# A four-layer graph network on one core: groups of 8 slots in the attention layers, and the edge stage in turns of 4 items

## The chip, the cores and the metric

One core of one Trainium2 chip runs the whole program. The metric is the device time of one execution in microseconds. Before the change the median of 3 runs is 8930.57 us (8919.11 to 8931.34).

## The reference, cut to what matters

6250 nodes with 128 features, 100000 edges sorted by target node, four edge types. Four layers, each followed by a residual sum and a layer norm:

```python
# layer 0: attention per edge type and target, 4 heads x 5 score vectors
alpha = einsum(leaky_relu(scores), softmax(confounder_probs));  a = exp(alpha - segment_max(alpha, type*N + dst))
out = segment_sum(xj * (a / segment_sum(a)) * importance[type], dst) + x @ W[0] + bias
# layer 1: three GAT layers, 4 heads of 32
e = leaky_relu(alpha_s[src] + alpha_d[dst]);  ex = exp(e - segment_max(e, dst)[dst])
out = segment_sum(xs[src] * ex / (segment_sum(ex)[dst] + eps), dst) + bias
# layer 2: edge MLP and node MLP
h = relu(concat(x[src], edge_attr) @ w1a + b1a);  h = relu(h @ w1b + b1b);  h = h @ w1c + b1c
agg = segment_sum(h, dst) / max(count, 1);  out = relu(concat(x, agg) @ w2a + b2a) @ w2b + b2b
# layer 3: sums by source node, then one product
```

## The kernel before, in words

**Data layout.** A first part sorts the nodes by in-degree and deals them to 49 tiles of 128 (one node per partition). The edges of a tile stand in *slots*: slot s holds for each of the 128 nodes its s-th incoming edge. A tile has as many slots as its highest degree (`dmax`, L543). An *item* is S = 4 slots of one tile; a tile takes ceil(dmax / 4) items. The slots without these gaps form a second list. `trips` holds turn counts, computed on DVE (L571 to L573): turns of U = 8 items, turns of RING x SLOTS = 32 slots (`turns_of_batches`), and one for layer 3.

**Attention of layer 0** (`attention`, L856): 28 turns of two batches of B = 4 items. Per batch DVE forms the scores, scales the gathered rows (L1128) and the carried sum (L1142), and PE adds them up. In the scores `zt` holds for each of the 16 slots 4 types x 20 values, and L1075 takes the maximum over the types with one reduction. POOL gathers 16 times a batch (L977). ACT runs the exponentials in `exps` (L990), copies the batch's slot records into a window of 16 (`win`, L1000 to L1005), and then stores the finished sums with `keep` (L1008). SP stores item records and window, fetches the records of the batch after next and the four own rows (L928 to L947).

**The three GAT layers** (`gat`, L1633): 25 turns of NB = RING = 2 batches of 16 slots. Each batch has one buffer `ring[b]` for 16 gathered rows per partition and one record buffer `fl[q]`. POOL gathers a batch with 16 indirect DMAs (L1757), when its records are there and `used[b]` says that the buffer is free. SP fetches the records of batch k+2 when batch k was gathered and its sums were `kept` (L1722 to L1727). On DVE a batch is `scores` (L1837) and `sums` (L1864). ACT's `exps` (L1807) writes the 64 weights `wt` (L1809), then the shrink factors (L1810) and signals `weighed` once, after both. `sums` loads 8 registers (4 tile numbers, 4 column numbers), waits for `weighed`, and for each of two halves fills `products`, then runs one scan (L1885). Then it copies the last column of each of four groups of 4 slots to its tile (L1889), with a drain each. In the first 24 turns PE, ACT and SP also multiply and store a chunk of edge attributes each batch.

**The edge stage** (L1941 to L2092): turns of U = 8 items. Per item u:

- SP fetches records for Q = U / 2 = 4 items into `rec[q]`, q = 0 or 1, when `rec_free[q]` says that their readers are done (L1977).
- POOL gathers the item with 5 indirect DMAs: hidden edge parts into `gh[u % 4]` (L1995) and four rows into `gx[u]`, a ring of 8 (L2000). It waits for the records, for `turned` (the item that had this `gx` was transposed) and for `joined`.
- DVE `join` (L2061) adds both, PE transposes (L2021), ACT takes the relu (L2050), PE multiplies by the second weight (L2031), DVE takes the relu and adds up (L2087). In its step for item g, DVE first joins item g+2, then sums item g. After the sum of the last item of a record buffer it increments `rec_free[q]`.

All stages are ordered by semaphores only; each ends in a barrier of all engines.

Of the kernel before, what the change touches and what calls it, by code (L numbers as in the profile page):

```python
# [16 lines left out]
NT = -(-N // P)  # L17
# [5 lines left out]
S = 4  # L23
B = 4
U = 2 * B

# [17 lines left out]
PADF = 128  # L44
RMAX = 160
# [19 lines left out]
def gnn(nc, xT, src, dst, windows, edges, W0, W0T, attI, attJ, probs, importance, bias0,  # L65
# [25 lines left out]
    with top:  # L91
# [42 lines left out]
        trips = sb("trips", [1, 3], i32)  # L134
# [15 lines left out]
        with ExitStack() as ph:  # L150
# [97 lines left out]
            tripi = sb("tripi", [1, 5], i32, ph)  # L248
# [209 lines left out]
            def _(dve):  # L458
# [84 lines left out]
                V.tensor_scalar(cnti[:, 0:1], dmax[:, :], 1.0, float(S - 1), ALU.max, ALU.add)  # L543
# [10 lines left out]
                V.tensor_scalar(cntf[:, 2:3], dmax[:, :], float(S), None, ALU.max)  # L554
# [13 lines left out]
                V.tensor_copy(tripi[:, 4:5], totals[:, 2:3])  # L568
                dve.drain()
                V.tensor_reduce(roundf[:, :], rgrid[:, :], AX.X, ALU.add)  # L570
                V.tensor_scalar(trips[:, 0:1], tripi[:, 1:2], U.bit_length() - 1, None, ALU.arith_shift_right)  # L571
                V.tensor_scalar(trips[:, 1:2], tripi[:, 2:3], (RING * SLOTS).bit_length() - 1, None, ALU.arith_shift_right)
                V.tensor_scalar(trips[:, 2:3], tripi[:, 3:4], (U * S).bit_length() - 1, None, ALU.arith_shift_right)  # L573
# [273 lines left out]

        def turns_of_slots(eng):

            return eng.value_load(trips[0:1, 2:3], min_val=1, max_val=(GMAX - PADI) // U)  # L850
# [5 lines left out]
        def attention(tag, T, table, own, acc, g, prod, zt):  # L856
# [12 lines left out]
            with ExitStack() as ph:  # L869
# [119 lines left out]
                def _(act):  # L989
                    def exps(k, b, i):  # L990
# [5 lines left out]
                        A.activation(shrink[b][:, :, :, :], shrink_arg[:, :, :, :], ACT.Exp).then_inc(shr_ok, 1)  # L996
                        act.wait_ge(slots_out[b], i * 32 + 32)
                        act.sem_inc(gate_a, 1)
                        at = [act.value_load(spot[b][0:1, u:u + 1], min_val=0, max_val=SLOTS - S) for u in range(B)]
# [21 lines left out]
                    exps(0, 0, 0)  # L1021
                    with act.Fori(0, n) as i:
                        for b in range(2):
# [38 lines left out]
                def _(dve):  # L1062
                    def scores(i, b):
# [4 lines left out]
                        if T > 1:  # L1068
                            for u in range(B):
# [5 lines left out]
                            V.tensor_reduce(z[:, :, :, :].rearrange("p u s w -> p (u s) w"),  # L1075
                                            zt[:, :, :, :].rearrange("p u s (t w) -> p (u s) w t", t=T), AX.X, ALU.max)
# [129 lines left out]
        with ExitStack() as att:  # L1206
# [426 lines left out]
            def gat(l, count):  # L1633
# [5 lines left out]
                with ExitStack() as ph:  # L1639
                    fl = [sb(f"slot_records_{tag}{q}", [P, PB * SLOTS, FW], i32, ph) for q in range(NQ)]  # L1640
                    of_tile = [sb(f"of_tile_{tag}{v}", [NTP, SLOTS], fp32, ph) for v in range(2)]
                    same = sb(f"same_tile_{tag}", [1, B, S], fp32, ph)
                    in_tile = sb(f"slots_in_tile_{tag}", [1, B], fp32, ph)
                    last_col = sb(f"last_column_{tag}", [1, B], i32, ph)
# [18 lines left out]
                    args, weighed = sem(f"arguments_ready_{tag}"), sem(f"weights_ready_{tag}")  # L1663
# [164 lines left out]
                    def _(dve):  # L1828
# [8 lines left out]
                        def scores(i, b):  # L1837
                            k = i * NB + b
                            one_hot(*after(i, b))
                            tiles = fl[b // PB][0:1, of(b), R_J].rearrange("p (u s) -> p u s", s=S)  # L1840
                            V.tensor_tensor(same[:, :, :], tiles, bc(tiles[:, :, 0], 2, S), ALU.is_equal)
# [22 lines left out]
                        def sums(i, b):  # L1864
                            dve.sem_inc(gate_v, 1)
                            at = b % PB * SLOTS
# [5 lines left out]
                            half = H // 2  # L1872
                            for f in range(2):
# [8 lines left out]
                                if f:  # L1882
                                    last.then_inc(used[b], 1)
                                dve.drain()
                                V.tensor_tensor_scan(flat(tot[b % 2][:, rows, :]), flat(shrink[:, rows, :]), flat(prod[:, :, :]),  # L1885
                                                     0.0, ALU.mult, ALU.add)
                                dve.drain()
                            for u in range(B):
                                V.tensor_copy(flat(acc1[:, ds(js[u], 1), :]), tot[b % 2][:, :, ds(ks[u] + S * u, 1)].rearrange("p a c -> p (a c)"))  # L1889
                                last = V.drain()  # L1890
# [50 lines left out]
            with ExitStack() as ph:  # L1941
                NH, NQ = 4, 2
                Q = U // NQ
                rec = [sb(f"rec_m{q}", [P, Q, REC], i32, ph) for q in range(NQ)]
                gx, gh, h1, at = [], [], [], 0
                for u in range(U):
# [13 lines left out]
                gathered = [sem(f"gathered_m{u}") for u in range(U)]  # L1960
# [9 lines left out]
                def following(i, u):  # L1970

                    return (i, u + 1) if u < U - 1 else (i + 1, 0)

                @block.sync
                def _(sp):
                    def fetch(i, q):
                        sp.wait_ge(rec_free[q], i + 1)  # L1977
                        sp.dma_start(rec[q][:, :, :], rec_d[:, ds(i * U + q * Q, Q), :]).then_inc(rec_in[q], 16)

                    n = turns(sp)  # L1980
# [6 lines left out]
                def _(pool):  # L1987
                    def gather(i, u):
                        g, q, a = i * U + u, u // Q, u % Q
# [15 lines left out]
                    n = turns(pool)  # L2005
                    with pool.Fori(0, n) as i:
                        for u in range(U):
# [5 lines left out]
                def _(pe):  # L2013
                    def turn_over(i, u):

                        g = i * U + u
                        pe.wait_ge(joined, g + 1 + U)
# [7 lines left out]
                    def layer2(i, u):  # L2025
                        g = i * U + u
# [605 lines left out]
```

## Time and profile before

| | |
|---|---|
| median of 3 runs | 8930.57 us |
| the profiled execution | 8929.24 us |
| its span | 8927.5 us |
| busy shares | PE 51%, DVE 59%, ACT 17%, POOL 65% |
| mean TensorE clock | 0.676 of full |

The shares are averages over stages with different limits: in the page's 40 slices of 223 us POOL stands at 6 tenths in the layer-0 and GAT stages, 7 in the edge stage and 8 in the last one, while DVE stands at 9 tenths in slices 3 to 8 and at 5 or 6 later. DMA-issuing work of POOL shows as DMA_INDIRECT with about 0.95 us each.

### The profile page before, as it was taken

How to read it: one execution, taken by the hardware profiler on the slowest of the kernel's cores; microseconds unless marked ns; L12 is line 12 of the kernel's file. 1: busy time of each engine (PE TensorE's matmuls, PEld its weight loads, DVE VectorE, ACT ScalarE, POOL GpSimd, SP SyncE). 2: the span in 40 equal slices, each digit the busy share in tenths (PEclk: the TensorE clock that was granted, in tenths of full speed). 3: DMA queues.
4: the chain of work that ended last, by engine and by line, in shares of the span. 5: the costliest groups of instructions: out<-in, count | busy, mean ns of one | idle time of the engine just before them, and what ended most of it. 6: DMA issues, size and time to landing. Idle time of an engine off the chain costs nothing. (4 is left out here: it accounts for less than half of the span.)

```text
span 8927.5 us, 85117 instructions
## 1 busy us (share of the span) xinstructions
PE 4522.2 (51%) x14536; PEld 2785.8 (31%) x14536; DVE 5259.4 (59%) x12037; ACT 1537.2 (17%) x3063; POOL 5771.7 (65%) x5427
## 2 busy tenths in 40 slices
PE   7288888843333332222322224777777764444442
PEld 5133333322222232222222222333333333333332
DVE  6399999966666645555455555465555424333333
ACT  1322211121111211111211112111111120000002
POOL 1566666626666556666466663677777528888884
PEclk9688888865555555555555555899999865555555
DMA  2433333443333233333333332455555504444445
GB/s 70 143 64 62 61 61 61 61 100 101 99 99 100 80 88 98 98 99 101 74 98 99 97 99 65 143 166 167 166 166 166 112 18 36 36 36 36 36 36 108
DMA packets 658401, 805.01 MB, mean 90 GB/s; under 512 B 289378, under 2 KB 496661, under 8 KB 657174
## 3 DMA queue, kind: packets, MB, share of 16 engines
q0 software_dynamic: 317424, 531.92, 29.5%
q1 hardware_dynamic: 340902, 272.29, 10.0%
q8 instruction: 22, 0.36, 0.0%
q14 instruction: 53, 0.43, 0.0%
HBM read 575.15 MB, written 228.61 MB: 90 GB/s over the span
## 5 line engine op out<-in xcount | busy, mean ns | idle before, releaser
L1757 POOL DMA_INDIRECT big<-table_layer,slot_records_L x2400 | 2298.2, 958 | 1183.0 <-issue 730.6
L1776 PE MATMUL own_ps_L<-of_tile_L,big 50*128 50x16 f32 x1224 | 284.1, 370 | 2339.0 <-DVE fade_L L1861 2324.9
L2394 POOL DMA_INDIRECT sums_by_source<-msg,to x800 | 1252.2, 1565 | 260.7 <-issue 209.0
L977 POOL DMA_INDIRECT big<-table_layer,idx_L x912 | 930.5, 1020 | 507.6 <-issue 281.3
L2000 POOL DMA_INDIRECT big<-table_layer,rec_m x904 | 879.7, 973 | 275.5 <-issue 269.4
L1776 PEld LDWEIGHTS own_ps_L<-of_tile_L,big 50*128 50x128 f32 x1224 | 272.0, 324 | 2416.3 <-issue 2401.6
L2031 PE MATMUL ps<-big,w 128*128 128x512 f32 x1792 | 876.1, 635 | 0.0
L1049 PE MATMUL sums_L<-h,ident 128*128 128x512 f32 x1344 | 720.4, 686 | 162.9 <-DVE h L1128 162.9
L1885 DVE TENSOR_TENSOR_SCAN big<-h,products_L 128x1122 f32<-128x1122 f32 x300 | 747.5, 2492 | 24.7
L2336 PE MATMUL psM<-h,same 128*128 x1600 | 413.4, 440 | 647.5 <-issue 647.5
L1768 PE MATMUL psH_L<-w,h 128*128 128x256 f32 x1584 | 668.7, 605 | 24.9 <-DMA h<-in_edges 24.9
L2087 DVE SCALAR_TENSOR_TENSOR big<-ps,nbb,big 128x128 f32 x1792 | 544.7, 345 | 127.6 <-PE ps L2031 76.1
L2067 DVE TENSOR_TENSOR big<-big 128x256 f32<-128x256 f32 x904 | 325.7, 423 | 485.6 <-DMA big<-table_layer,rec_m 482.1
L1879 DVE TENSOR_TENSOR products_L<-products_L,big 128x512 f32<-128x512 f32 x600 | 604.1, 1052 | 0.0
L2336 PEld LDWEIGHTS psM<-h,same 128*128 128x128 f32 x1600 | 355.4, 327 | 715.7 <-issue 715.7
L1768 PEld LDWEIGHTS psH_L<-w,h 128*128 128x128 f32 x1584 | 485.0, 317 | 136.0 <-issue 25.2
L1875 DVE COPY products_L<-big 128x66 f32<-128x66 f32 x300 | 82.3, 274 | 739.9 <-issue 729.0
L1049 PEld LDWEIGHTS sums_L<-h,ident 128*128 128x128 f32 x1344 | 290.9, 223 | 603.5 <-issue 601.4
L2031 PEld LDWEIGHTS ps<-big,w 128*128 128x128 f32 x1792 | 352.4, 208 | 365.6 <-issue 365.6
L2021 PE MATMUL psX<-ident,big 128*128 128x128 f32 x1800 | 269.7, 298 | 366.0 <-DVE big L2067 364.9
L2050 ACT ACTIVATE big<-psX 128x1024 f32<-128x1024 f32 x225 | 230.4, 1024 | 1236.4 <-PE psX L2021 1231.2
L2378 DVE TENSOR_TENSOR to<-away,rec_s 128x4 uint32<-128x4 f32 x200 | 33.1, 166 | 675.5 <-POOLq L2393 672.9
(438 smaller groups left out, 7602.8 us busy)
## 6 DMA issues: line engine op xcount, KB each, us to landing
hidden_edge_parts<-big SPq DMA_DIRECT2D x72, 768.0 KB
hidden_edge_parts<-big SPq DMA_DIRECT2D x72, 640.0 KB, 3.1
big<-table_layer,slot_records_L POOLq DMA_INDIRECT x2400
h<-in_edges SPq DMA_DIRECT2D x75, 384.0 KB
h<-in_edges SPq DMA_DIRECT2D x72, 320.0 KB, 3.0
table_layer<-xr SPq DMA_DIRECT2D x49, 298.0 KB, 2.7
big<-table_layer,idx_L POOLq DMA_INDIRECT x912
big<-table_layer,rec_m POOLq DMA_INDIRECT x904, 2.9
```

Of the source, the lines that this page charges most:

```text
L977: G.indirect_dma_start(out=g[b][:, u, s, :], out_offset=None, in_=table, in_offset=bass.IndirectOffsetOnAxis(ap=at, axis=0)).then_inc(gath ...
L1049: PE.matmul(sums[b][u][:, 0:T * D], ident[:, :], prod[PROD[u]][:, s, :], start=(s == 0), stop=False, skip_group_check=True)
L1757: G.indirect_dma_start(out=ring[b][:, s, :], out_offset=None, in_=tab1_d[l], in_offset=bass.IndirectOffsetOnAxis(ap=fl[q][:, at + s, R_POS ...
L1768: last = PE.matmul(psH[:, c * HID:(c + 1) * HID], eT[b % 2][:, c * P:(c + 1) * P], w1[:, 1, :], start=True, stop=True)
L1776: last = PE.matmul(own_ps[:, c * SLOTS:(c + 1) * SLOTS], own1T[:, c * P:(c + 1) * P], of_tile[b % 2][:, :], start=True, stop=True)
L1879: last = V.tensor_tensor(p4[:, c, 0:C, 1:SLOTS + 1], bc(wt[:, hd, :], 1, C), ring[b][:, :, hd * C:(hd + 1) * C].rearrange("p s c -> p c s" ...
L1885: V.tensor_tensor_scan(flat(tot[b % 2][:, rows, :]), flat(shrink[:, rows, :]), flat(prod[:, :, :]), 0.0, ALU.mult, ALU.add)
L2000: G.indirect_dma_start(out=gx[u][:, s, :], out_offset=None, in_=tab2_d, in_offset=bass.IndirectOffsetOnAxis(ap=rec[q][:, a, s * FW + R_POS ...
L2031: last = PE.matmul(ps2[u % 2][:, f * S * P:(f + 1) * S * P], w2[:, k, f * P:(f + 1) * P], h1[u % 2][:, k * S * P:(k + 1) * S * P], start=( ...
L2087: V.scalar_tensor_tensor(t, ps2[u % 2][:, (f * S + s) * P:(f * S + s + 1) * P], nbb[:, f:f + 1], t, ALU.max, ALU.add)
L2336: last = PE.matmul(psM[v][:, s * P:(s + 1) * P], same[v][:, s, :], flat(h[:, ds(js[s], 1), :]), start=True, stop=True)
L2394: G.indirect_dma_start(out=sum_d[s], out_offset=bass.IndirectOffsetOnAxis(ap=to[u][:, s:s + 1], axis=0), in_=msg[u][:, s, :], in_offset=No ...
```

## The change

- Preparation: `dmax` is clamped to at least GS = 8; a fourth trip count is computed, turns of UM = 4 items.
- Layer 0: the window of slot records is laid by `lay_slots` after the four `keep`s of the batch, no longer inside `exps`; the first of its four places is the constant 0. The reduction over the types becomes two element-wise maxima.
- GAT: groups of GS = 8 slots (two a batch) take the place of groups of 4 (four a batch). ACT signals after the weights (`weighed`) and after the shrink factors (`faded`). The register loads stand behind the two scans.
- Edge stage: U = 8 becomes UM = 4 everywhere: 4 `gx` buffers, records for Q = 2 items, turns of 4 items.

```diff
+UM = 4
+GS = 8
+GPB = SLOTS // GS
...
-                        at = [act.value_load(spot[b][0:1, u:u + 1], min_val=0, max_val=SLOTS - S) for u in range(B)]
+                        at = [0] + [act.value_load(spot[b][0:1, u:u + 1], min_val=0, max_val=SLOTS - S) for u in range(1, B)]
...
                                 keep(js[u], run_z[b][:, :, u], sums[b][u - 1] if u else sums[1 - b][B - 1])
+                            lay_slots(1 - b, i + b)
...
-                            V.tensor_reduce(z[:, :, :, :].rearrange("p u s w -> p (u s) w"),
-                                            zt[:, :, :, :].rearrange("p u s (t w) -> p (u s) w t", t=T), AX.X, ALU.max)
+                            V.tensor_tensor(zt[:, :, :, 0:2 * ZW], zt[:, :, :, 0:2 * ZW], zt[:, :, :, 2 * ZW:4 * ZW], ALU.max)
+                            dve.drain()
+                            V.tensor_tensor(z[:, :, :, :], zt[:, :, :, 0:ZW], zt[:, :, :, ZW:2 * ZW], ALU.max)
...
-                            A.activation(wt, z[:, :, :], ACT.Exp)
+                            A.activation(wt, z[:, :, :], ACT.Exp).then_inc(weighed, 1)
                             A.activation(shrink[:, :, :].rearrange("p (h c) s -> p h c s", h=H)[:, :, :, 1:SLOTS + 1],
-                                         bc(fade[:, :, :], 2, C + 1), ACT.Exp).then_inc(weighed, 1)
+                                         bc(fade[:, :, :], 2, C + 1), ACT.Exp).then_inc(faded, 1)
...
-                            js = [dve.value_load(fl[b // PB][0:1, at + S * u, R_J:R_J + 1], min_val=0, max_val=NT)
-                                  for u in range(B)]
-                            ks = [dve.value_load(last_col[0:1, u:u + 1], min_val=1, max_val=S) for u in range(B)]
                             dve.wait_ge(weighed, i * NB + b + 1)
...
                                 if f:
                                     last.then_inc(used[b], 1)
+                                else:
+                                    dve.wait_ge(faded, i * NB + b + 1)
+                                    dve.sem_inc(gate_v, 1)
                                 dve.drain()
                                 V.tensor_tensor_scan(flat(tot[b % 2][:, rows, :]), flat(shrink[:, rows, :]), flat(prod[:, :, :]),
                                                      0.0, ALU.mult, ALU.add)
+                                if f:
+                                    ks = [dve.value_load(last_col[0:1, u:u + 1], min_val=1, max_val=GS) for u in range(GPB)]
+                                else:
+                                    js = [dve.value_load(fl[b // PB][0:1, at + GS * u, R_J:R_J + 1], min_val=0, max_val=NT)
+                                          for u in range(GPB)]
                                 dve.drain()
-                            for u in range(B):
+                            for u in range(GPB):
...
-                Q = U // NQ
+                Q = UM // NQ
...
-                        sp.dma_start(rec[q][:, :, :], rec_d[:, ds(i * U + q * Q, Q), :]).then_inc(rec_in[q], 16)
+                        sp.dma_start(rec[q][:, :, :], rec_d[:, ds(i * UM + q * Q, Q), :]).then_inc(rec_in[q], 16)
...
-                        pool.wait_ge(joined, g + U - NH + 1)
+                        pool.wait_ge(joined, g + UM - NH + 1)
```

## Rows read from the trace of the kernel before

**Rows 1.** Windows of three stages: length, busy us (instructions) per engine, clock, DMA.
```profile
700.00:1700.00 1000.00, 812.80 (x1600) 331.25 (x1600) 921.03 (x1880) 198.75 (x640) 652.45 (x640) 0.86 0.32 62
4400.00:5350.00 950.00, 277.14 (x807) 220.37 (x808) 549.34 (x1152) 147.26 (x128) 650.91 (x682) 0.56 0.36 98
5800.00:6900.00 1100.00, 840.64 (x2767) 427.43 (x2768) 659.74 (x2076) 177.17 (x173) 836.74 (x864) 0.94 0.59 166
```

**Rows 2.** Row gathers of the three layers: ns min/median/max, first to last start.
```profile
L1757 POOL DMA_INDIRECT big<-table_layer,slot_records_L x800: 946/952/1757, 1949.2 to 3076.9; - x160
L1757 POOL DMA_INDIRECT big<-table_layer,slot_records_L x800: 946/952/1067, 3160.1 to 4270.8; - x160
L1757 POOL DMA_INDIRECT big<-table_layer,slot_records_L x800: 946/952/1060, 4338.7 to 5453.9; - x160
```

**Rows 3.** Timeline of layer 3: start, us, engine, line, [idle before <-releaser].
```profile
4716.98 0.95 POOL L1757 DMA_INDIRECT big<-table_layer,slot_records_L  x1 [0.31 <-issue]
...
4720.68 0.26 DVE L1846 TENSOR_TENSOR z_L<-own_ps_L,big 128x64 f32<-128x64 f32 x1 [1.72 <-DMA big<-table_layer,slot_records_L]
...
4722.99 1.95 ACT L1810 ACTIVATE h<-fade_L 128x2112 f32<-128x2112 f32 x1
...
4727.62 0.27 DVE L1875 COPY products_L<-big 128x66 f32<-128x66 f32 x1 [4.82 <-issue]
...
4739.25 0.27 DVE L1889 COPY big<-big  x1 [0.20 <-issue]
...
4742.45 0.95 POOL L1757 DMA_INDIRECT big<-table_layer,slot_records_L  x1 [3.44 <-DMA slot_records_L<-slot_records]
```

**Rows 4.** Edge stage, two lines: count, ns, first to last start.
```profile
L1995 POOL DMA_INDIRECT big<-hidden_edge_parts,rec_m x226: 947/951/1194, 5626.2 to 7075.9; - x113
L2087 DVE SCALAR_TENSOR_TENSOR big<-ps,nbb,big x1792: 334/343/353, 5648.9 to 7091.4; 128x128 f32 x200
```

**Rows 5.** Timeline of the start of the edge stage.
```profile
5637.54 0.95 POOL L2000 DMA_INDIRECT big<-table_layer,rec_m  x1 [0.30 <-issue]
...
5640.32 1.44 DVE L2067 TENSOR_TENSOR big<-big 128x256 f32<-128x256 f32 x4 [4.84 <-DMA big<-table_layer,rec_m]
...
5641.90 1.96 PE L2021 MATMUL psX<-ident,big 128*128 128x128 f32 x8 [4.39 <-DVE big L2067]
...
5643.65 5.03 PE L2031 MATMUL ps<-big,w 128*128 128x512 f32 x8
...
5648.86 2.67 DVE L2087 SCALAR_TENSOR_TENSOR big<-ps,nbb,big 128x128 f32 x8 [0.79 <-PE ps L2031]
...
5654.18 2.66 DVE L2087 SCALAR_TENSOR_TENSOR big<-ps,nbb,big 128x128 f32 x8
```

**Rows 6.** Timeline of the end of the edge stage.
```profile
7051.93 2.65 DVE L2087 SCALAR_TENSOR_TENSOR big<-ps,nbb,big 128x128 f32 x8
...
7054.88 0.33 SPq L1978 DMA_DIRECT2D rec_m<-item_records  x1
...
7058.59 1.43 DVE L2067 TENSOR_TENSOR big<-big 128x256 f32<-128x256 f32 x4 [4.00 <-DMA big<-table_layer,rec_m]
...
7068.29 1.43 DVE L2067 TENSOR_TENSOR big<-big 128x256 f32<-128x256 f32 x4 [5.70 <-DMA big<-table_layer,rec_m]
```

**Rows 7.** Groups by line and shape on DVE: count, busy us, mean ns.
```profile
L1075 DVE TENSOR_REDUCE z_L<-h 128x320 f32<-128x1280 f32 x57 | 131.9, 2315 | 4.2
...
L1079 DVE TENSOR_TENSOR z_L<-z_L,big 128x320 f32<-128x320 f32 x57 | 28.1, 492 | 22.2 <-DMA big<-table_layer,idx_L 14.0 <-issue 7.1
...
L1537 DVE TENSOR_TENSOR xr<-xr,h 128x640 f32<-128x640 f32 x9 | 7.4, 826 | 0.7
```

**Rows 8.** Timeline of one batch of the layer-0 attention.
```profile
1034.54 0.23 ACT L1003 ACTIVATE slots_L<-rec_L 128x32 uint16 x1 [0.15 <-issue]
...
1040.01 0.58 ACT L1012 ACTIVATE big<-sums_L 128x512 f32 x1
...
1040.55 3.66 SPq L936 DMA_DIRECT2D own_L<-own_parts_layer  x4
```

More of the change, by code:

```diff
@@ L568, in _ @@
                 V.tensor_copy(tripi[:, 4:5], totals[:, 2:3])
+                V.tensor_scalar(tripi[:, 5:6], totals[:, 0:1], float(UM - 1), None, ALU.add)
                 dve.drain()
@@ L1641, in gat @@
                     of_tile = [sb(f"of_tile_{tag}{v}", [NTP, SLOTS], fp32, ph) for v in range(2)]
-                    same = sb(f"same_tile_{tag}", [1, B, S], fp32, ph)
-                    in_tile = sb(f"slots_in_tile_{tag}", [1, B], fp32, ph)
-                    last_col = sb(f"last_column_{tag}", [1, B], i32, ph)
+                    same = sb(f"same_tile_{tag}", [1, GPB, GS], fp32, ph)
+                    in_tile = sb(f"slots_in_tile_{tag}", [1, GPB], fp32, ph)
+                    last_col = sb(f"last_column_{tag}", [1, GPB], i32, ph)
                     z = sb(f"z_{tag}", [P, H, SLOTS], fp32, ph)
@@ L1839, in scores @@
                             one_hot(*after(i, b))
[L1840 to L1841 removed]
+                            tiles = fl[b // PB][0:1, of(b), R_J].rearrange("p (u s) -> p u s", s=GS)
+                            V.tensor_tensor(same[:, :, :], tiles, bc(tiles[:, :, 0], 2, GS), ALU.is_equal)
                             V.tensor_copy(lift[:, :, 1:SLOTS + 1], bc(fl[b // PB][:, of(b), R_LIFT].bitcast(fp32), 1, H))
@@ L1942, in gnn @@
                 NH, NQ = 4, 2
-                Q = U // NQ
+                Q = UM // NQ
                 rec = [sb(f"rec_m{q}", [P, Q, REC], i32, ph) for q in range(NQ)]
                 gx, gh, h1, at = [], [], [], 0
-                for u in range(U):
+                for u in range(UM):
                     v, at = room(at, S, HID)
@@ L1959, in gnn @@
                 rec_free = [sem(f"rec_free_m{q}") for q in range(NQ)]
-                gathered = [sem(f"gathered_m{u}") for u in range(U)]
+                gathered = [sem(f"gathered_m{u}") for u in range(UM)]
                 gate, gate_v = sem("gate_m"), sem("gate_mv")
@@ L2003, in gather @@
                                                  ).then_inc(gathered[u], 16)
-                    n = turns(pool)
+                    n = turns_of_edges(pool)
                     with pool.Fori(0, n) as i:
-                        for u in range(U):
+                        for u in range(UM):
                             gather(i, u)
@@ L2014, in turn_over @@
                     def turn_over(i, u):
-                        g = i * U + u
-                        pe.wait_ge(joined, g + 1 + U)
+                        g = i * UM + u
+                        pe.wait_ge(joined, g + 1 + UM)
                         pe.wait_ge(act1, g + 1)
@@ L2035, in _ @@
                     pe.sem_inc(lin2, 2)
-                    pe.sem_inc(turned, U)
-                    n = turns(pe)
+                    pe.sem_inc(turned, UM)
+                    n = turns_of_edges(pe)
                     turn_over(0, 0)
                     with pe.Fori(0, n) as i:
-                        for u in range(U):
+                        for u in range(UM):
                             turn_over(*following(i, u))
@@ L2046, in relu1 @@
                     def relu1(i, u):
-                        g = i * U + u
+                        g = i * UM + u
                         act.wait_ge(lin2, g + 1)
-                        act.wait_ge(turned, g + 1 + U)
+                        act.wait_ge(turned, g + 1 + UM)
                         A.activation(h1[u % 2], psX[u % 2][:, :], ACT.Relu).then_inc(act1, 1)
                     act.sem_inc(act1, 2)
-                    n = turns(act)
+                    n = turns_of_edges(act)
                     relu1(0, 0)
                     with act.Fori(0, n) as i:
-                        for u in range(U):
+                        for u in range(UM):
                             relu1(*following(i, u))
@@ L2072, in _ @@
                     dve.sem_inc(summed, 2)
-                    dve.sem_inc(joined, U)
-                    n = turns(dve)
+                    dve.sem_inc(joined, UM)
+                    n = turns_of_edges(dve)
                     join(0, 0)
@@ L2077, in _ @@
                     with dve.Fori(0, n) as i:
-                        for u in range(U):
-                            g, q = i * U + u, u // Q
+                        for u in range(UM):
+                            g, q = i * UM + u, u // Q
                             join(*following(*following(i, u)))
```

33 lines of the change are left out of this document (20 added, 13 removed).

## The prediction

> **What bounds the kernel now.** I read the windows first, stage by stage, then the timelines inside each stage. [rows 1] shows the layer-0 attention (DVE busy 921 of 1000 us), a GAT layer (no engine above 651 of 950) and the edge stage (864 gathers in 1100 us). Layer 0 is bound by DVE. The edge stage is bound by POOL's issue: a gather takes 0.95 us after a gap of 0.30 [rows 5], 1.25 us, and 1100 / 864 = 1.273 us is the mean, so POOL hardly ever waits there.
>
> A GAT layer is bound by neither. POOL's first and last of 800 gathers stand 1127.7, 1110.7 and 1115.2 us apart [rows 2], against 799 x 1.273 = 1017 us if it never waited. [rows 3] has the loop: sums kept at 4739.52 (4739.25 + 0.27); the records for the batch after next let POOL start at 4742.45, 2.93 us later; 16 gathers take 15 x 1.256 + 0.95 = 19.8 us; the last one of the batch before ends at 4717.93 and DVE starts on it at 4720.68, 2.75 us for the landing; from there to the kept sums 18.84 us. With two buffers this loop spans two batches: (2.93 + 19.8 + 2.75 + 18.84) / 2 = 22.2 us a batch, and 1110.7 us / 50 is 22.2. So in this stage DVE's time *from landing to kept* sets the pace together with POOL.
>
> **GAT: a shorter chain on DVE.** Between the end of the scores (4722.80: the copy's start minus its idle 4.82) and the copy at 4727.62 DVE does nothing but load 8 registers; ACT has the weights at about 4723.0 and the shrink factors at 4724.94 [rows 3]. After the change the copy starts about 0.4 us after the scores: -4.4 us. The shrink factors are wanted only ahead of the first scan, after two copies and two products (some 2.4 us later, about 4725.6), so `faded` costs nothing; it would cost up to 1.95 us were the products not between. The four register loads left (8 took at most 4.8 us, so 2 take 1.2) stand behind scans of 2.49 us; were they not hidden, they add 2.4. Two of four tail copies go, about 0.5 us each with their drains: -1.1 (between -0.9 and -1.3). The chain falls from 18.84 to 13.3 us, the loop to (2.93 + 19.8 + 2.75 + 13.3) / 2 = 19.4 us a batch. That is under POOL's own 16 x 1.256 = 20.1, so POOL's issue is late next: 1017 us a layer. Even with unhidden loads the loop is 20.6. Gain 110.7 + 93.7 + 98.2 = 302.6 us; the last batch of each layer, which no gather covers, ends 5.5 us earlier, three times: 16.5. **-319 us**, between -360 (every gather at 1.256) and -220 (loads not hidden, hidden-edge traffic on SP's queue ahead of the record fetch). Groups of 8 need no padding: by the reference's `dst` the 49 tiles have 799 slots, the smallest tile 8, so there stay 25 turns.
>
> **Layer 0.** The reduction takes 2315 ns for 1280 inputs; in its place come maxima of 640 and 320 elements, 826 and 492 ns on the same shapes elsewhere [rows 7], and one drain gap of about 0.08. Saved 0.92 us, 57 times, all on DVE, which binds: **-53 us** (-20 to -60). By the Trainium skill ("VectorE: DVE Perf Modes", section "The perf-mode tier table (the rule you actually need)") both forms run at the plain rate for fp32; an element per cycle of 0.96 GHz would make 1.33 us for the reduction and 1.00 for the maxima, a gain of at most 0.33 us each time, 19 us in all. The trace disagrees with that rule for this strided reduction: 2.3 us, not 1.3. The window of slot records is laid later: its last copy ends at 1034.77, and ACT's last `keep`, now ahead of it, at 1040.59 [rows 8], so SP's store and the own rows behind it come up to 5.8 us later, at 1046.4 for 1040.55. They are read by the batch after next, over 20 us later, and no other engine waits for that store sooner: 0, up to +10 us if SP's queue slips. One register load less on ACT: 0.
>
> **The edge stage: records come late.** Its pace was POOL's 5 x 1.273 = 6.4 us an item. DVE gives a record buffer back after the sum of its last item, and in that step it has just joined the item two ahead. With buffers of 4 items the records for items g+5 to g+8 were asked for after the sum of g, while POOL was on g+4. With buffers of 2, the records for g+3 and g+4 are asked for after the sum of g, which follows the join of g+2: POOL has finished g+2 long ago and holds nothing it may issue. So each pair of items is a closed loop:
>
> - ten gathers, 9 x 1.273 + 0.95 = 12.4 us;
> - landing: last gather ends 5638.49, join starts 5640.32 [rows 5], 1.83;
> - join 1.43, sum 2.66 [rows 5];
> - from the end of the sum to POOL's start: SP issues at +0.30 (7054.58 to 7054.88 [rows 6]), and the same record fetch took 2.93 in all in [rows 3].
>
> Sum 21.25 us a pair. PE adds to it: for the odd item's sum DVE needs layer 2 of that item, which PE does behind the transposes of the even one. The even item lands at 5 x 1.273 - 0.30 + 1.83 = 7.9 us into the loop; from the start of a join to the sum that waits for PE took 8.54 us (5640.32 to 5648.86 [rows 5]) with a PE that had been idle 4.39 us. That is 16.4, where the odd join is done at 15.7: +0.8. **22.05 us a pair** against 12.7. The bounds are 21.0 (1.25 us a gather, warm PE) and 24.2 (PE at the lower clock throughout, below). The smaller ring of rows adds no wait: a row buffer is free once the item four before was transposed, earlier than the records; the four buffers of edge parts were as few before.
>
> The reference's degrees make 218 items. They took 28 turns of 8 = 224 and take 55 turns of 4 = 220. The stage ran from POOL's start at 5626.2 to 7091.4 + 0.34 [rows 4]: 1465.6 us. After: item 4 is gathered 2.93 us after the sum of item 1, which ends at 5656.84 [rows 5], 33.6 us in. Then 108 pairs x 22.05 = 2381, and a last pair without a fetch, 12.4 + 1.83 + 1.43 + 2.66 + 0.8 = 19.1. Padding items read one row for all 128 partitions; their joins stand 9.7 us apart (7058.59 to 7068.29 [rows 6]) though POOL had issued them; two pairs of them add about 10. Together 2444 us, **+978** (+865 to +1225).
>
> **Sum.** 8929.2 (the profiled execution; its span is 8927.5, the median of three runs 8930.6) - 319 - 53 + 978 = **9535 us**. The preparation adds a handful of one-element instructions, under 1 us.
>
> **Rivals.**
>
> 1. *PE stays at its lower clock in the edge stage.* In [rows 1] the mean granted clock is 0.94 with PE busy 841 of 1100 us, 4.86 us an item, and 0.56 in the GAT layers, where PE is idle for over half of the time. In the new loop PE waits about 9 us in each pair. At 1.2 GHz throughout an item costs 4.86 x 0.94 / 0.5 = 9.1 us, the odd sum starts at 7.9 + 1.5 + 9.1 = 18.5 instead of 16.4, +2.1 x 108 = +227: 9762 us. Against it: after the idle 4.39 us of [rows 5] the 8 matmuls took 5.03 us and not twice their warm time, and each pair has one unbroken stretch of some 11 us. The Trainium skill ("TensorE: Matmul & The Clock Gate", section "Loop structure matters more than you think") says that a long DMA wait ahead of every burst of matmuls makes the burst run cold; that is this rival, and the trace agrees in part, since the burst begins cold. Chance 0.15.
> 2. *The GAT layers keep their pace,* because a wait that I take as covered (records, SP's queue behind the hidden-edge stores, PE's own parts) takes the place of the removed 5.5 us. For it: the margin is only 20.1 against 19.4. Against it: the loop explains 22.2 to a tenth. Then 9535 + 300 = 9835 us; half of it lies in the range. Chance 0.08 for most of the gain lost.
> 3. *Faster: POOL isn't held up by the records.* If the records of a pair landed before POOL had finished the pair before, the edge stage would keep 12.7 us a pair, less four padding items of about 9 us: 8929 - 319 - 53 - 36 = 8521 us. It decides at the point where the sum's end + 2.93 comes no later than POOL's end of issue; by the rows it comes 1.83 + 1.43 + 2.66 + 2.93 = 8.9 us later. It would need a buffer to be freed earlier than the sum. Chance 0.03.
>
> **How the numbers follow.** The forecast has 0.70, with 9440 to 9640 as its own range; the rivals 0.15, 0.08 and 0.03; 0.04 is left for mixtures near no change. What a measurement of this kernel can tell from no change is 0.2%, 18 us. Range 9430 to 9780: it takes in the first rival and half of the second. Faster 0.04, within 0.2% 0.01, slower 0.95.
>
> **What would show it.** GAT: 799 gathers in about 1017 us, POOL's waits for slot records gone, the copy L1875 idle under 0.6 us before. Layer 0: two maxima of 0.83 and 0.49 us, batches 0.9 us shorter. Edge stage: POOL waits about 9 us for `rec_m` once in two items, 109 times, nearly 1000 us in all, and POOL's busy time unchanged; the granted clock between 0.6 and 0.9. I am wrong if POOL doesn't wait for `rec_m`, if GAT batches stay at 22 us, or if the clock falls to 0.5.

## The result, and the profile after

The changed kernel takes 9597.2 us (median of 8 runs, 9588.3 to 9605.9), the kernel before 8920.4 (8 runs, 8916.2 to 8931.3): a ratio of 1.0755, interval 1.0744 to 1.0767. It is slower by 7.5%; forecast were 9535 us and the range 9430 to 9780. The profiled execution of after took 9603.1 us with a span of 9601.2, against the 8927.5 of before: 673.7 us more.

Waits of DVE and POOL in the edge stage of the changed kernel (waiting line <- releaser: us in all, times, longest), and the window of 2200 us inside the stage, with the columns of [rows 1]:

```profile
DVE big L2108 <- PE ps L2052: 78.0, 65, 3.1
...
POOL big L2016 <- DMA rec_m<-item_records: 1083.4, 109, 14.2
POOL big L2021 <- issue: 270.7, 887, 0.3
...
5400.00:7600.00 2200.00, 1094.25 (x3168) 582.89 (x3167) 755.61 (x2376) 202.59 (x198) 950.11 (x990) 0.74 0.34 95
```

POOL waits for the records once a pair, 109 times, 9.9 us each time; only the first two pairs, whose records are fetched at the start of the stage, are free of it. 990 gathers in 2200 us are 22.2 us for ten, where the 864 in 1100 us of [rows 1] are 12.7. The time of a single gather has not changed; it is the gap ahead of every tenth gather that has. The clock granted to TensorE has fallen from 0.94 to 0.74. Two lines bound the stage, as in [rows 4]:

```profile
L2016 POOL DMA_INDIRECT big<-hidden_edge_parts,rec_m x222: 945/949/965, 5301.5 to 7749.3; - x111
L2108 DVE SCALAR_TENSOR_TENSOR big<-ps,nbb,big x1760: 332/343/353, 5324.5 to 7765.1; 128x128 f32 x196
```

From 5301.5 to 7765.1 + 0.34 it lasts 2463.9 us, against 1465.6. One turn of the loop of a pair, from the timeline of after:

```profile
6300.24 1.43 DVE L2088 TENSOR_TENSOR big<-big 128x256 f32<-128x256 f32 x4 [10.84 <-DMA big<-table_layer,rec_m]
...
6303.73 0.95 POOL L2021 DMA_INDIRECT big<-table_layer,rec_m  x1 [0.30 <-issue]
...
6306.48 1.43 DVE L2088 TENSOR_TENSOR big<-big 128x256 f32<-128x256 f32 x4 [2.23 <-DMA big<-table_layer,rec_m]
...
6308.21 2.66 DVE L2108 SCALAR_TENSOR_TENSOR big<-ps,nbb,big 128x128 f32 x8 [0.31 <-PE ps L2052]
...
6311.18 0.33 SPq L1999 DMA_DIRECT2D rec_m<-item_records  x1
...
6313.84 0.95 POOL L2016 DMA_INDIRECT big<-hidden_edge_parts,rec_m  x1 [9.16 <-DMA rec_m<-item_records]
```

POOL issues the last gather of a pair at 6303.73 and ends it at 6304.68. DVE joins at 6306.48, sums until 6310.87, SP asks for the next records at 6311.18, and POOL goes on at 6313.84: a gap of 9.16 us, in which nothing of the stage that depends on POOL can go ahead.

Rows of the GAT layers (gathers as in [rows 2], timeline as in [rows 3]) and of layer 0 (groups as in [rows 7]):

```profile
L1774 POOL DMA_INDIRECT big<-table_layer,slot_records_L x800: 947/952/1976, 1892.5 to 2956.2; - x160
L1774 POOL DMA_INDIRECT big<-table_layer,slot_records_L x800: 946/952/1092, 3031.4 to 4052.6; - x160
L1774 POOL DMA_INDIRECT big<-table_layer,slot_records_L x800: 946/952/1098, 4114.6 to 5135.3; - x160
...
4504.41 0.26 DVE L1863 TENSOR_TENSOR z_L<-own_ps_L,big 128x64 f32<-128x64 f32 x1 [3.96 <-DMA big<-table_layer,slot_records_L]
...
4506.77 0.27 DVE L1887 COPY products_L<-big 128x66 f32<-128x66 f32 x1 [0.29 <-ACT products_L L1826]
...
4517.33 0.27 DVE L1909 COPY big<-big  x1 [0.21 <-issue]
...
4524.67 0.26 DVE L1863 TENSOR_TENSOR z_L<-own_ps_L,big 128x64 f32<-128x64 f32 x1 [4.12 <-DMA big<-table_layer,slot_records_L]
...
L1090 DVE TENSOR_TENSOR h<-h 128x640 f32<-128x640 f32 x57 | 47.1, 826 | 4.3
L1092 DVE TENSOR_TENSOR z_L<-h 128x320 f32<-128x320 f32 x57 | 28.1, 493 | 4.2
```

The copy stands 0.29 us behind ACT's weights, not 4.82 behind the scores. From the start on a landed batch to the kept sums it takes 4504.41 to 4517.60, 13.2 us. Batches are 20.26 us apart, and DVE now waits about 4 us for gathers in each: POOL's issue sets the pace. The two maxima take 0.826 and 0.493 us in the place of 2.315.

Where the 673.7 us come from, stage by stage:

| part | forecast | measured |
|---|---|---|
| edge stage, first gather to end of last sum | +978 | +998.3 (2463.9 − 1465.6) |
| layer 0, first maximum to last | −53 | −58.8 (1352.3 − 1411.1) |
| GAT, first gather to last, three layers | −302.6 | −248.0 (−64.0, −89.5, −94.5) |
| rest, tails of the layers among it | −16.5 | −17.8 (what is left) |

### The profile page after: what moved, and what is told of

The parts are those of the page before. It is cut to its first block and busy times, and to the rows that moved or that the text cites. A ratio compares the mean times of both kernels' runs of the same rounds, so it can differ in the third digit from the quotient of the medians.

```text
span 9601.2 us, 82372 instructions
## 1 busy us (share of the span) xinstructions
PE 4629.0 (48%) x14472; PEld 2871.8 (30%) x14472; DVE 5125.3 (53%) x11749; ACT 1531.5 (16%) x3059; POOL 5784.5 (60%) x5407
## 5 line engine op out<-in xcount | busy, mean ns | idle before, releaser
L988 POOL DMA_INDIRECT big<-table_layer,idx_L x912 | 961.6, 1054 | 418.9 <-issue 293.3
L2021 POOL DMA_INDIRECT big<-table_layer,rec_m x888 | 854.7, 963 | 271.0 <-issue 271.0
L2016 POOL DMA_INDIRECT big<-hidden_edge_parts,rec_m x222 | 210.8, 949 | 1253.1 <-DMA rec_m<-item_records 1218.9
L2042 PE MATMUL psX<-ident,big 128*128 128x128 f32 x1768 | 335.8, 352 | 1246.8 <-DVE big L2088 1246.6
L2052 PE MATMUL ps<-big,w 128*128 128x512 f32 x1760 | 932.4, 680 | 0.0
L2042 PEld LDWEIGHTS psX<-ident,big 128*128 128x128 f32 x1768 | 271.8, 182 | 1414.2 <-DVE big L2088 720.4
L2052 PEld LDWEIGHTS ps<-big,w 128*128 128x128 f32 x1760 | 383.0, 230 | 402.1 <-issue 402.1
```

The source lines that it names most:

```text
L988: G.indirect_dma_start(out=g[b][:, u, s, :], out_offset=None, in_=table, in_offset=bass.IndirectOffsetOnAxis(ap=at, axis=0)).then_inc(gath ...
L2021: G.indirect_dma_start(out=gx[u][:, s, :], out_offset=None, in_=tab2_d, in_offset=bass.IndirectOffsetOnAxis(ap=rec[q][:, a, s * FW + R_POS ...
L2042: last = PE.transpose(psX[u % 2][:, (f * S + s) * P:(f * S + s + 1) * P], gx[u][:, s, f * P:(f + 1) * P], ident[:, :])
L2052: last = PE.matmul(ps2[u % 2][:, f * S * P:(f + 1) * S * P], w2[:, k, f * P:(f + 1) * P], h1[u % 2][:, k * S * P:(k + 1) * S * P], start=( ...
```

## The experiments

All ratios are to the kernel before, run on the same chip beside each.

**Turns of 8 again, all the rest as changed.**

```diff
-UM = 4
+UM = 8
```

> The kernel after with the edge stage back in turns of 8 items, 8 gathered items, records for 4. Theory (late records are the whole loss, the rest of the change is a gain): POOL's waits for rec_m fall from 1219 us to under 40, the edge stage takes 1466 us again instead of 2464, the whole 9597 - 998 = 8600 us (8580 to 8625). Rival (part of the loss sits elsewhere, for example in the attention layers): above 8700 us.

Measured: 8598.1 us, ratio 0.9635 (0.9619 to 0.9651). POOL's waits in the edge stage:

```profile
POOL big L2016 <- DMA rec_m<-item_records: 14.8, 2, 13.4
POOL big L2021 <- issue: 270.0, 886, 0.3
```

Waits of 1083.4 us become 14.8. The edge stage lasts 1466 us, and 999 us of the whole time are gone with them. With the edge stage back, the rest of the change makes the kernel 3.65% faster than before.

**The ring of gathered rows small, turns and records as before.** The edit keeps four row buffers but records for 4 items.

```diff
-UM = 4
+UM = 8
+NX = 4
...
-                for u in range(UM):
+                for u in range(NX):
                     v, at = room(at, S, HID)
...
-out=gx[u][:, s, :]
+out=gx[u % NX][:, s, :]
```

> The kernel after with turns of 8 items and records for 4, but only 4 buffers of gathered rows. Theory (the record buffers set the loop, the ring of rows does not bind): as the run with 8 buffers, 8600 us, within 15 us of it. Rival (the ring of 4 rows holds POOL up, since it can't be more than 4 items ahead of the transposes): POOL waits for PE psX, and the stage takes over 1600 us, the whole over 8730 us.

Measured: 8602.0 us, 0.964 (0.9624 to 0.9656), the time of the run before. PE's release of a row buffer costs POOL 14 waits of at most 0.3 us:

```profile
POOL big L2022 <- PE psX L2043: 4.3, 14, 0.3
POOL big L2022 <- DMA rec_m<-item_records: 3.0, 10, 0.3
```

Of "turns of 4, ring of 4, records for 2" this clears the ring of 4. Turns of 4 are not in this run; they are in the two runs with records per item below.

**The edge stage alone in the kernel before.** Its block is replaced by the one of the changed kernel; the rest stays.

```diff
+UM = 4
...
-                Q = U // NQ
+                Q = UM // NQ
...
-                        sp.dma_start(rec[q][:, :, :], rec_d[:, ds(i * U + q * Q, Q), :]).then_inc(rec_in[q], 16)
+                        sp.dma_start(rec[q][:, :, :], rec_d[:, ds(i * UM + q * Q, Q), :]).then_inc(rec_in[q], 16)
```

> The kernel before with the edge stage of the kernel after and nothing else. Theory (the stages are separate in time, so their parts add up): 8922 + 998 = 9920 us (9900 to 9940). Rival (the shorter attention layers brought part of the loss or gain through what they leave behind, clock or queues): off by more than 30 us.

Measured: 9912.9 us, 1.1116 (1.1099 to 1.1133). The wait is the same one without the rest of the change (columns as in [rows 7]):

```profile
L2002 POOL DMA_INDIRECT big<-hidden_edge_parts,rec_m x222 | 210.7, 949 | 1248.5 <-DMA rec_m<-item_records 1214.3 <-issue 34.1
```

So the stages add up: 9912.9 − 9597.2 = 316 us is what the rest of the change gains beside this edge stage, and with turns of 8 it gains 325.

**Turns of 4, four record buffers of one item each.** The same storage as two buffers of two, but the records run three items ahead and not two.

```diff
-                NH, NQ = 4, 2
+                NH, NQ = 4, 4
...
                     fetch(n, 0)
+                    fetch(n, 1)
```

> The kernel after with the same 4 items of records in 4 buffers of 1 in place of 2 buffers of 2; turns of 4 and ring of 4 stay. Theory: the records of item g+4 are asked for after the sum of g, POOL still has g+3 to issue, and the loop spans two items: 5.98 + 1.83 + 1.43 + 2.66 + 2.93 = 14.8 us for two items, 7.4 us an item against 11.0; the stage takes about 1660 us, the whole about 8790 us (8750 to 8850). Rival (turns of 4 or the ring of 4 are what costs): it stays near 9597 us.

Measured: 8869.7 us, 0.9941 (0.9921 to 0.9961). 727 us of the loss are gone with no more storage. Gathers of the edge parts, one to an item:

```profile
6007.38 0.95 POOL L2017 DMA_INDIRECT big<-hidden_edge_parts,rec_m  x1 [1.05 <-DMA rec_m<-item_records]
...
6015.01 0.95 POOL L2017 DMA_INDIRECT big<-hidden_edge_parts,rec_m  x1 [1.59 <-DMA rec_m<-item_records]
...
6022.15 0.95 POOL L2017 DMA_INDIRECT big<-hidden_edge_parts,rec_m  x1 [0.90 <-DMA rec_m<-item_records]
```

In the items shown the wait is 0.9 to 1.6 us. Over the whole stage:

```profile
L2017 POOL DMA_INDIRECT big<-hidden_edge_parts,rec_m x222: 945/949/1217, 5297.5 to 7023.1; - x111
its engine sat idle before it (us, times) until:
  DMA rec_m<-item_records: 458.5, 169
```

One of these waits is the 136.9 us ahead of the stage; the other 168 make 322 us, 1.5 us an item in place of 9.9 a pair. From 5297.5 to 7023.1 items stand 7.8 us apart on the mean, where 7.4 was expected; 0.4 us times 220 items is about the 80 us by which 8869.7 lies above the expected 8790; it is 20 us above the range. The direction is shown, the size was short. Which term of the loop was short was not taken apart.

**Records freed ahead of the sum.** All reads of the record buffer by DVE are register loads made before it waits for layer 2; the buffer can be given back there.

```diff
+                            if u % Q == Q - 1:
+                                dve.sem_inc(rec_free[q], 1)
                             dve.wait_ge(lin2, g + 3)
...
                             last.then_inc(summed, 1)
-                            if u % Q == Q - 1:
-                                dve.sem_inc(rec_free[q], 1)
```

> The kernel after, but DVE gives the record buffer back once it has read the tile number, ahead of the wait for PE and of the sum. Theory: the sum (2.66 us) and what PE adds (0.8) leave the closed loop, 22.05 falls to about 18.8 us a pair, 108 times: -350 us, 9250 us (9200 to 9300). Rival (the loop closes over PE: transposes, layer 2, sum): under 50 us of gain, above 9540 us.

Measured: 9140.5 us, 1.0245 (1.0224 to 1.0265): a gain of 457 us, some 110 more than expected and 60 us below the range.

```profile
6206.14 1.43 DVE L2088 TENSOR_TENSOR big<-big 128x256 f32<-128x256 f32 x4 [2.53 <-DMA big<-table_layer,rec_m]
6207.00 18.08 SPq L1999 DMA_DIRECT2D rec_m<-item_records  x2
...
6209.56 0.95 POOL L2016 DMA_INDIRECT big<-hidden_edge_parts,rec_m  x1 [5.18 <-PE psX L2042]
```

(The second row merges two fetches of SP; the one that counts here starts at 6207.00.) SP issues 0.86 us after the *start* of the join, before that join has ended. The register loads and the increment run while DVE's join is under way, so not only the sum and PE's part left the loop but the join as well. The loop is 12.4 + 1.83 + 0.86 + 2.56 = 17.7 us, which is the distance of two even joins in the trace (6199.60 to 6217.31). So the sum did stand in the loop of the changed kernel: what set its pace was all that stood ahead of the signal. The profile puts POOL's wait down to PE here, because PE's transposes of the item just joined ended last before it, at 6208.79. By the kernel POOL waits only for the transposes of the item four before, which were over long ago, so the records are what it waited for; that is argued from the code and from the sum of the loop.

**Both: records per item, freed early.** The edits of the two runs above together.

```diff
-                NH, NQ = 4, 2
+                NH, NQ = 4, 4
...
+                            if u % Q == Q - 1:
+                                dve.sem_inc(rec_free[q], 1)
                             dve.wait_ge(lin2, g + 3)
```

> The kernel after with both record edits: 4 buffers of 1 item, given back once DVE has read the tile number. Turns of 4 and the ring of 4 stay. Theory: POOL may start item g+4 at 5.98 + 1.83 + 0.86 + 2.6 = 11.3 us after item g+2, less than the 12.7 us that it needs for two items, so it waits no more; against turns of 8 there are 4 padding items less, about 8 us each: 8598 - 32 = 8565 us (8550 to 8590). Rival (small fetches and waits of their own keep POOL back): over 8620 us.

Measured: 8613.7 us, 0.9652 (0.9637 to 0.9666), 24 us above the forecast range and 6 below what the rival asked: neither of the two holds as put. Turns of 4 with a ring of 4 rows are then within 16 us of turns of 8, although they have four padding items fewer. Waits of POOL:

```profile
POOL big L2017 <- DMA rec_m<-item_records: 154.6, 10, 135.5
POOL big L2017 <- issue: 73.7, 194, 0.7
POOL big L2017 <- PE psX L2043: 22.2, 18, 1.8
```

The records no longer lead: without the 135.5 us ahead of the stage POOL waits 19 us for them in 9 waits. What remains beside that is small waits that the profile puts down to PE's transposes, some 22 us.

**The two maxima alone in the kernel before.**

```diff
-                            V.tensor_reduce(z[:, :, :, :].rearrange("p u s w -> p (u s) w"),
-                                            zt[:, :, :, :].rearrange("p u s (t w) -> p (u s) w t", t=T), AX.X, ALU.max)
+                            V.tensor_tensor(zt[:, :, :, 0:2 * ZW], zt[:, :, :, 0:2 * ZW], zt[:, :, :, 2 * ZW:4 * ZW], ALU.max)
+                            dve.drain()
+                            V.tensor_tensor(z[:, :, :, :], zt[:, :, :, 0:ZW], zt[:, :, :, ZW:2 * ZW], ALU.max)
```

> The kernel before with the two element-wise maxima in place of the reduction and nothing else. Theory: all that layer 0 gained (58.8 us from first to last maximum in the trace after) is this, 2.315 us against 0.826 + 0.493 + 0.08, 57 times: -52 to -59 us, about 8865 us. Rival (the window laid after the sums are kept brings part of it): under 35 us of gain.

Measured: 8859.6 us, 0.9929 (0.9916 to 0.9943), 65 us less with some 12 us either way. The forecast 53 and the 58.8 of the trace both lie in that interval.

**Signals and register loads of the GAT layers alone in the kernel before,** groups of 4 kept.

```diff
-                            js = [dve.value_load(fl[b // PB][0:1, at + S * u, R_J:R_J + 1], min_val=0, max_val=NT)
-                                  for u in range(B)]
-                            ks = [dve.value_load(last_col[0:1, u:u + 1], min_val=1, max_val=S) for u in range(B)]
                             dve.wait_ge(weighed, i * NB + b + 1)
...
+                                else:
+                                    dve.wait_ge(faded, i * NB + b + 1)
```

> The kernel before with two signals and the register loads behind the scans, groups of 4 as before (8 loads, 4 copies). Theory (a loop over two batches that POOL's issue cuts off): chain 14.4 us, loop (25.5 + 14.4) / 2 = 19.9 us a batch, below POOL's 20.1 to 20.4, so nearly all of the gain of the GAT change: -250 us, 8670 us (8650 to 8695). Rival (the gain goes with the DVE time removed, 4.4 of 5.5 us): -208 us, 8712 us.

Measured: 8674.8 us, 0.9719 (0.9704 to 0.9734).

**Groups of 8 alone in the kernel before,** signals and loads in their old places.

```diff
+GS = 8
+GPB = SLOTS // GS
...
-                            for u in range(B):
+                            for u in range(GPB):
```

> The kernel before with groups of 8 slots, one signal, and the 4 register loads that are left ahead of the wait. Theory (the same loop): two copies less (1.1 us) and four loads less (2.4 us) leave a chain of 15.3 us, (25.5 + 15.3) / 2 = 20.4 us a batch, at POOL's own pace: about -225 us, 8695 us (8670 to 8730). Rival (the gain goes with the time removed, 3.5 of 5.5 us): -165 us, 8755 us. By the theory this gain and that of the run with signals and loads add up to far more than both together brought.

Measured: 8689.7 us, 0.9741 (0.9726 to 0.9755). Alone the one edit brings about 250 us and the other 235; the whole GAT change brings about 260 (the run with turns of 8 less the maxima: 325 − 65). Either one suffices to bring DVE's chain down to POOL's issue, and what the second one takes off is time that DVE then waits for gathers, the 4 us of each batch above.

**The window of slot records later, alone in the kernel before.** `lay_slots(1 - b, i + b)` goes behind the four `keep`s, first place constant.

```diff
                                 keep(js[u], run_z[b][:, :, u], sums[b][u - 1] if u else sums[1 - b][B - 1])
+                            lay_slots(1 - b, i + b)
```

> The kernel before with the layer-0 window laid after the kept sums and nothing else. Theory (the store has over 20 us to spare): no change, 8922 us within 8, and the batches of layer 0 keep their length. Rival (ACT's order mattered to DVE's or PE's waits): over 15 us of gain or loss.

Measured: 8920.9 us, 0.9999 (0.999 to 1.0008). The interval leaves at most 0.1% either way.

**Padding items whose edge parts lie apart, turns of 8.** A padding item fills up the last turn; its results are not used, and all its 128 partitions read one row. This run spreads its edge parts, the next one its gathered rows as well.

```diff
-UM = 4
+UM = 8
...
+                V.tensor_scalar(padr[0][:, :, R_EID], place[:, :].to_broadcast([P, PADI]), float(S * HID), None, ALU.mult)
```

> The kernel after with the edge stage in turns of 8, and the padding items' hidden edge parts read from 128 different places in place of one. Theory (the padding items are slow because all partitions read one place of 4 KB; the last joins of the edge stage stood 8 to 12 us apart with POOL done): their joins come 6.3 us apart, -15 to -30 us, 8575 us (8565 to 8590). Rival (it is the four row gathers, whose padding rows are one row still, or the end of POOL's loop): joins as far apart as before, 8598 us within 8.

Measured: 8586.7 us, 0.963 (0.9616 to 0.9643). The time lies in the forecast range, but the sign that was named failed: the joins of the last items are still 6.8 to 8.8 us apart, 7.6 on the mean, and the stage is 5 us shorter (1461 for 1466). The edge parts were not the main cause.

**Padding items whose row gathers lie apart as well.**

```diff
-                V.memset(padr[1][:, :, 0:S], PADROW)
+                V.tensor_scalar(padr[1][:, :, 0:S], place[:, :].unsqueeze(2).to_broadcast([P, PADI, S]), float(T4), None, ALU.mult)
```

> The run with the padding items' hidden edge parts apart (8587 us, last joins still 7.6 us apart), and the padding slots' row gathers now read 128 different rows as well. Theory (any gather whose 128 partitions read one place is slow to land): the last joins of the edge stage come about 6.3 us apart, and POOL's last wait for records falls under 6 us: 10 to 20 us less, about 8572 us. Rival (the end of the stage is slow for another reason): joins still over 7.5 us apart, 8587 us within 6.

Measured: 8572.8 us (8570.8 to 8576.6), 0.961 (0.9597 to 0.9623), the fastest kernel of this study, 25 us below the run with turns of 8 and 14 below the run before. The ends of the two stages, first with all partitions on one row:

```profile
6722.66 1.44 DVE L2088 TENSOR_TENSOR big<-big 128x256 f32<-128x256 f32 x4 [3.62 <-DMA big<-table_layer,rec_m]
...
6730.55 1.43 DVE L2088 TENSOR_TENSOR big<-big 128x256 f32<-128x256 f32 x4 [3.89 <-DMA big<-table_layer,rec_m]
...
6738.64 1.43 DVE L2088 TENSOR_TENSOR big<-big 128x256 f32<-128x256 f32 x4 [4.08 <-DMA big<-table_layer,rec_m]
...
6747.10 1.14 POOL L2016 DMA_INDIRECT big<-hidden_edge_parts,rec_m  x1 [13.38 <-DMA rec_m<-item_records]
```

and with the rows apart:

```profile
6708.43 1.43 DVE L2089 TENSOR_TENSOR big<-big 128x256 f32<-128x256 f32 x4 [2.23 <-DMA big<-table_layer,rec_m]
...
6715.09 1.43 DVE L2089 TENSOR_TENSOR big<-big 128x256 f32<-128x256 f32 x4 [2.55 <-DMA big<-table_layer,rec_m]
...
6718.57 0.95 POOL L2022 DMA_INDIRECT big<-table_layer,rec_m  x1 [0.30 <-PE psX L2043]
...
6721.38 1.43 DVE L2089 TENSOR_TENSOR big<-big 128x256 f32<-128x256 f32 x4 [2.29 <-DMA big<-table_layer,rec_m]
...
6724.86 0.95 POOL L2022 DMA_INDIRECT big<-table_layer,rec_m  x1 [0.30 <-issue]
...
6726.11 0.95 POOL L2017 DMA_INDIRECT big<-hidden_edge_parts,rec_m  x1 [0.30 <-issue]
...
6730.65 1.43 DVE L2089 TENSOR_TENSOR big<-big 128x256 f32<-128x256 f32 x4 [5.04 <-DMA big<-table_layer,rec_m]
```

On one row the joins are 7.9 and 8.1 us apart, apart they are 6.7 and 6.3, POOL's pace. With the joins late the records are late too, and POOL's wait of 13.38 us is gone in the second.

The same trace holds a control. POOL gathers two more items, 224 and 225, for a turn that does not come. The edge stage takes its rows from what layer 0 has written into the item records, and layer 0 never passes these two, so their four row gathers still read one row, by the code. Item 223, spread, lands 1.9 us after POOL's last gather (6719.52 to 6721.38); item 224, on one row, lands after 4.8 us (6725.81 to 6730.65), and its join stands 9.3 us behind the one before.

The stage shortens from 1466 to 1452 us. In the two profiled executions, 30 us apart, another 14 us lie ahead of the stage, whose first gather starts at 5289.9 in place of 5303.9. The edit reaches there too, because the field that it changes is the one layer 0 gathers by: from the last maximum of layer 0 to the first gather of layer 1 it takes 125.9 us in place of 129.2. In the run with only the edge parts spread, which touches nothing ahead of the stage, the stage starts at 5298.7, so about 5 us of such a difference can be the scatter of single executions. How much of the rest is the edit stays open.

## Why the prediction was right, and where its sizes were off

**The edge stage: right, 20 us short.** The mechanism is shown from three sides: 109 waits for the records, 999 us gone with records for 4 items, and the ring of rows without effect. The loop's terms were 12.4, 1.83, 1.43, 2.66 and 2.93. In the trace above the landing is 1.80, join and sum are the same, and sum's end to POOL's start is 2.97. PE added 78.0 us in 65 waits, 0.7 a pair where 0.8 was put down. The mean of 22.2 us for ten gathers against the forecast 22.05 makes 16 of the 20 us. The pairs vary: in the one shown POOL waited 9.16 us, on the mean 9.94, at the longest 14.2. Over all 109 waits of the trace the mean is made of 2.24 us for the landing, 1.42 for the join, 0.68 in which DVE waits for PE, 2.66 for the sum and 2.94 from its end to POOL's start. So the term that was put too low is the landing, 1.83 us for 2.24: its median is 1.84 us, but in about every fourth pair it is 2.7 to 4.4 us, and 7.2 in the last, a pair of padding items.

**The GAT layers: mechanism right, layer 1 over-sized.** The chain was to be 13.3 us and is 13.2; batches were to be 20.1 apart and are 20.26; the copy's idle is 0.29. Layers 2 and 3 gave 89.5 and 94.5 for a forecast 93.7 and 98.2. The failing term is the 110.7 us of layer 1, which measured 64.0, 47 of the 55 us missing from the three. It was worked out as if all that the layer's gathers took beyond 1017 us came from the loop. Part of it is a wait at the layer's start, which nothing in the change touches. Row gathers near the start of layer 1, of before and then of after:

```profile
2015.41 0.95 POOL L1757 DMA_INDIRECT big<-table_layer,slot_records_L  x1 [25.70 <-DMA slot_records_L<-slot_records]
```

```profile
1913.69 12.41 SPq L1720 DMA_DIRECT2D sums_by_source<-big  x1
...
1960.12 0.95 POOL L1774 DMA_INDIRECT big<-table_layer,slot_records_L  x1 [26.76 <-DMA slot_records_L<-slot_records]
```

A store on SP's queue that zeroes `sums_by_source` stands ahead of the slot records, so POOL waits 25.70 us in the kernel before and 26.76 in the changed one. Taking that off the 110.7 leaves 85, where 64.0 came. The other 21 us stand mostly in single gathers that are slow in this layer of the changed kernel: 34 of the 800 take 1.2 to 2.0 us, against 6 in the kernel before and none in the other two layers, and the 800 together are busy 781 us for the 763 of each other layer. Without the wait the layer takes 1063.7 − 26.76 = 1037 us, the other two 1021. That the store is what delays the records is read from the order on the queue (four such stores, then the edge attributes, then the records at 1956.51); no run here moved it. A sign of it stood in [rows 2]: layers 2 and 3, with the same code, were 17 and 12 us shorter than layer 1 already before the change.

**Layer 0: right.** 0.996 us saved a batch in the instructions (2.315 − 0.826 − 0.493), and 58.8 in the stage for a forecast 53. The row of the reduction, and not the Trainium skill's rule ("VectorE: DVE Perf Modes", section "The perf-mode tier table (the rule you actually need)"), gave the size. By an estimate from that rule, which puts both forms at the plain rate, at most 19 us were to be had; both the trace and the run with the maxima alone (65 us, some 12 either way) disagree. The two maxima cost 1.29 ns and 1.54 ns an output element, the reduction 1.8 ns for each of 1280 inputs.

**What was costed at nothing** was nothing or too small to see: the window laid later (0.9999), the row ring of 4 at turns of 8 (0.964 against 0.9635), `faded` (DVE waits 0.29 us for the weights, and the chain measured 13.2 with `faded` in it).

**The rivals.** PE at its lower level throughout would have made 9762 us; the granted clock was 0.74 over the stage, between the two levels of 1.2 and 2.4 GHz, which is neither. In the trace of after the eight matmuls of layer 2 took 4.55 us in the even item of the pair shown, from 6303.49, and 5.21 and 3.60 us in the even and the odd item of another, from 6575.24 and 6581.16. The trace therefore agrees in part only with the Trainium skill's rule of the cold burst ("TensorE: Matmul & The Clock Gate", section "Loop structure matters more than you think"): the even item behind the wait is slow, and the odd item takes 3.60 us again. GAT keeping its pace fell with the batches at 20.26 us. The faster case fell with the 109 waits; its condition, that a buffer be freed ahead of the sum, was tried in the run with the increment moved, and even then 9140.5 us remain, because the signal still comes behind the start of the last join.

**What stays open.** Which term of the loop was short in the run with records per item (7.8 us an item for 7.4); how much of the 14 us ahead of the edge stage the spread rows bring; why single gathers in layer 1 of the changed kernel take up to 2 us; and what makes the last 16 us between turns of 8 and turns of 4 with records per item freed early: the waits for records and for the row ring, or the work of more turns.

## What to carry to other kernels

Count how far ahead a ring lets the *issuer* run, from the instruction that gives the buffer back and not from its size: a ring of 2 x 2 items freed after the second item's sum left POOL nothing to issue, and one of 4 x 1 items, or the same ring freed at its last read, gave back 727 and 457 of about 1000 us. Signal a buffer free at the last read. Two gains in one loop add only until the next engine is reached: 250 and 235 us made 260.

## What the runs showed of the hardware that was not expected

- Gathers in which all 128 partitions read one row land slower: joins stood 7.9 to 8.1 us apart at turns of 8, and 6.3 to 6.7 with the rows spread, while POOL issued them at the same 0.95 us each. Within the trace with spread rows an item on one row landed after 4.8 us and the spread one before it after 1.9.
- DVE's register loads and a semaphore increment run beside a vector instruction still under way: SP acted 0.86 us after the start of a join of 1.43 us.
